# Three norms take their root after the transposition, and layer 1 and the layer 0 MLP are reordered, in a four-layer conditioned transformer on 8 cores

## The diff under test

- Norms 2a, 2m and 3a: the centred tokens (for 3a the tokens themselves) are transposed while the root is computed. The root column is then broadcast and transposed into a second bank, and hT is the product of the two. The folding of the scales into the weights is gone; the scale is multiplied in on the transposed tokens (xa), which are kept in SBUF until the root is there.
- The roots of 1a and 2a move from GpSimd to ScalarE (logarithm and exponential), with the table loads and copies reordered around them.
- Layer 0's MLP adds the residual and the bias ahead of the up products, and the first up bias ahead of the attention's output product.
- Layer 1 spreads the maximum of k from a repeated column, without a diagonal; the maxima of q are spread by GpSimd, v is copied by VectorE, and bq1 is added by the exponential.
- Biases and shifts of layer 2's attention are added during the norm 1s; the shift of 2m goes through up2 as single columns. Nearly all keep_warm matmuls are gone. Load order and the order of layer 0's first modulation differ a little.

```diff
...
-ACT_ROOTS = ("0m", "2m")
+ACT_ROOTS = ("0m", "1a", "2a", "2m")
 GATED = (5, 6, 7, 0)
-FOLDED = [("2a", 3 * D), ("2m", F), ("3a", 3 * D)]
+SPREAD = ("2a", "2m", "3a")
+TURNED = {"2a": (2, 0), "2m": (7, 6), "3a": (6, 3)}
 ATTENTIONS = (0, 2, 3)
+Q_BANK = {0: 4, 2: 3, 3: 4}
...
-            root("1a")
+            pool.wait_ge(max_q_ready, 1)
+            nc.gpsimd.tensor_copy(neg_max_wide[:, :, :], neg_max_q[:, :, :].broadcast_to([T, H, HD])).then_inc(max_q_spread, 1)
...
+            root("0m")
             table("gelu_and_others")
             gelu(0)
+            table("natural_log_exp_and_others")
             copy_x("down", 0, "1a")
-            table("natural_log_exp_and_others")
...
+            root("1a")
...
+            nc.scalar.activation(hs[:, :], bank(0), ACT.Silu, scale=mod_a[:, n:n + 1], bias=mod_b[:, n:n + 1]).then_inc(hs_ready, 1)
+            table("natural_log_exp_and_others")
+            root("2a")
             copy_x("out", 1, "2a")
-            table("natural_log_exp_and_others")
-            copy_turned("2a")
...
             copy_x("out", 2, "2m")
+            root("2m")
...
+            def centre(which, src):
+                dve.wait_ge(var_ready, norm_no(which))
+                nc.vector.tensor_scalar(xhat[:, :], src, mv[:, 0:1], None, ALU.subtract).then_inc(xhat_ready, 1)
...
             def modulate(which):
+                n = NORMS.index(which)
+                if which in SPREAD:
+                    dve.wait_ge(mod_ready, mod_no(which))
+                    dve.wait_ge(centred, SPREAD.index(which) + 1)
+                    link(nc.vector.tensor_scalar(xa[:, :], bank(TURNED[which][0]), mod_a[:, n:n + 1], None, ALU.mult), (turned, norm_no(which)))
+                    nc.vector.tensor_tensor(hT[:, :], bank(TURNED[which][1]), xa[:, :], ALU.mult).then_inc(hT_ready, 1)
+                    return
...
+                nc.vector.scalar_tensor_tensor(diag_down0[:, :], ident, vcol("bdown0"), bank(5), ALU.mult, ALU.mult)\
+                    .then_inc(diag_down0_ready, 1)
...
                 dve.wait_ge(cond_done, done)
-                n = NORMS.index(which)
-                nc.vector.tensor_tensor(mod_b[:, n:n + 1], bank(b, 1, 0), vcol(f"bshift{which}"), ALU.add)
-                return nc.vector.tensor_scalar(mod_a[:, n:n + 1], bank(b, 1, D), vcol(f"bscale{which}"), 1.0, ALU.add, ALU.add)
+                nc.vector.tensor_scalar(mod_a[:, n:n + 1], bank(b, 1), vcol(f"bscale{which}"), 1.0, ALU.add, ALU.add)
+                dve.wait_ge(cond_done, done + 1)
+                return nc.vector.tensor_tensor(mod_b[:, n:n + 1], bank(b + 1, 1), vcol(f"bshift{which}"), ALU.add)
...
+            dve.wait_ge(lin_done, 1)
+            nc.vector.tensor_reduce(neg_max_k[:, :], bank(0), AX.X, ALU.max, negate=True).then_inc(max_k_ready, 1)
+            dve.wait_ge(lin_done, 2)
+            nc.vector.tensor_reduce(neg_max_q[:, :, 0], bank(1).rearrange("p (h d) -> p h d", d=HD), AX.X, ALU.max, negate=True)\
+                .then_inc(max_q_ready, 1)
+            dve.wait_ge(lin_done, 3)
+            nc.vector.tensor_copy(v_lin[:, :], bank(5)).then_inc(v_lin_ready, 1)
+            dve.wait_ge(cond_done, 5)
...
+            statistics("1s", y[:, :])
+            dve.wait_ge(c_spread, 1)
+            wait_weights(dve, "o1")
+            nc.vector.tensor_tensor(w_out1[:, :], wcol("o1"), bank(2), ALU.mult).then_inc(w_out1_ready, 1)
+            dve.wait_ge(cond_done, 6)
+            conditions(bank(6, 4 * WIDE).rearrange("p (n t) -> p n t", t=WIDE)[:, :, 0], "bcond2m", 4, 4).then_inc(cnd_ready, 1)
+            normalise("1s", y[:, :])
...
+            dve.wait_ge(sum_done, sum_no("out", 1))
+            statistics("2a", bank(STREAM))
+            centre("2a", bank(STREAM))
+            dve.wait_ge(up2_cols_done, 1)
+            nc.vector.tensor_tensor(up2_cols[:, :], bank(1, FC), vec[:, VCOL["bup2"]], ALU.add).then_inc(up2_cols_ready, 1)
+            modulate("2a")
             attention(2)
...
+            statistics("2m", bank(STREAM))
+            dve.wait_ge(x_ready, sum_no("out", 2))
+            centre("2m", x[:, :])
             modulate("2m")
...
+            squares_base("3a")
+            modulate("3a")
...
+            def centred_turn(which, src):
+                nc.tensor.transpose(bank(TURNED[which][0]), src, ident).then_inc(centred, 1)
+            def spread_root(which):
+                wait_root(pe, which)
+                nc.tensor.transpose(bank(TURNED[which][1]), rstd[:, :].broadcast_to([T, D]), ident).then_inc(turned, 1)
...
-                    pe.wait_ge(w_down0_ready, 1)
+                    pe.wait_ge(diag_down0_ready, 1)
                     mm(bank(STREAM), ones[:, :], diag_down0[:, :], start=False, stop=False)
                 elif (kind, layer) == ("out", 1):
-                    pe.wait_ge(bias_o1_ready, 1)
-                    per_column(STREAM, bias_o1[:, :], start=False)
+                    pass
...
+                elif layer == 2:
+                    mm(bank(6), shift_b, wv, start=False, stop=False)
+                    pe.wait_ge(mod_ready, mod_no("2m"))
+                    wait_weights(pe, "up2")
+                    for c in range(FC):
+                        if c == FC - 1:
+                            pe.wait_ge(xhat_ready, norm_no("2a"))
+                            centred_turn("2a", xhat[:, :])
+                        m = NORMS.index("2m")
+                        last = mm(bank(1, 1, c), wcol("up2", c), mod_b[:, m:m + 1])
+                    last.then_inc(up2_cols_done, 1)
+                    spread_root("2a")
+                else:
+                    pe.wait_ge(mod_ready, mod_no("3a"))
+                    wait_weights(pe, "q3")
+                    mm(bank(5), wk, shift_b, stop=False)
+                    mm(bank(7), wq, shift_b, stop=False)
...
+                    masks(range(1))
+                    pe.wait_ge(x_ready, sum_no("down", 2))
+                    centred_turn("3a", x[:, :])
+                    mm(bank(4), wq, shift_b, stop=False)
+                    masks(range(1, 2))
+                    spread_root("3a")
+                    masks(range(2, 3))
+                pe.wait_ge(hT_ready, hT_no(which))
...
                     last = mm(bank(6, at=D), vcol("bgate0a").broadcast_to([128, T]), ident, start=False)
+                elif layer == 3:
+                    last = mm(bank(6), shift_b, wv, start=False)
...
                 if layer == 0:
+                    per_feature(0, "bup0", 0)
...
+                    turn("0m")
+                    add_x("down", 0)
+                else:
+                    for c in range(2):
+                        mm(bank(c), ident, up2_cols[:, c:c + 1].broadcast_to([128, T]), stop=False)
+                    pe.wait_ge(xhat_ready, norm_no("2m"))
+                    centred_turn("2m", xhat[:, :])
+                    for c in range(2, FC):
+                        mm(bank(c), ident, up2_cols[:, c:c + 1].broadcast_to([128, T]), stop=False)
+                    spread_root("2m")
...
                 pe.wait_ge(hT_ready, hT_no(f"{layer}m"))
+                wait_weights(pe, f"up{layer}")
+                for c in range(FC):
+                    mm(bank(c), wcol(f"up{layer}", c), hT[:, :], start=False).then_inc(up_done, 1)
+                wait_weights(pe, f"down{layer}")
                 if layer == 0:
...
+                    pe.wait_ge(w_down0_ready, 1)
...
-            turn("1a", IDLE["norm", 1, "a"])
+            turn("1a")
+            per_column(2, vcol("bk1"))
+            per_column(5, vcol("bv1"))
...
             mm(bank(1), hT[:, :], wcol("q1"), start=False).then_inc(lin_done, 1)
+            mm(bank(2), hT[:, :], wcol("k1"), start=False, stop=False)
             mm(bank(5), hT[:, :], wcol("v1"), start=False).then_inc(lin_done, 1)
...
             pe.wait_ge(max_k_ready, 1)
-            mm(bank(2), ones[:, :], diag_max_k[:, :], start=False).then_inc(lin_done, 1)
-            pe.wait_ge(max_q_ready, 1)
-            mm(bank(3), neg_max_wide[:, :, :].rearrange("p h d -> p (h d)"), ident, start=False).then_inc(lin_done, 1)
-            pe.wait_ge(lin_copied, 2)
+            mm(bank(2), neg_max_k[:, :].broadcast_to([D, T]), ident_r[:, :], start=False).then_inc(lin_done, 1)
+            mm(bank(3), wcol("q1"), hT[:, :], stop=False)
+            pe.wait_ge(max_q_spread, 1)
+            mm(bank(3), neg_max_wide[:, :, :].rearrange("p h d -> p (h d)"), ident_r[:, :], start=False).then_inc(lin_done, 1)
...
+            pe.wait_ge(v_lin_ready, 1)
...
+            mm(bank(2), vcol("c").broadcast_to([128, T]), ident).then_inc(c_spread, 1)
+            condition(6, 0, "cond2m")
+            condition(6, 2, "cond3", last=True)
+            pe.wait_ge(bias_o1_ready, 1)
+            per_column(STREAM, bias_o1[:, :], start=False)
...
+            per_feature(7, "bq2")
+            pe.wait_ge(mod_ready, mod_no("2a"))
+            wait_weights(pe, "q2")
+            mm(bank(7), wcol("q2"), shift_2a, start=False, stop=False)
```

(192 more changed lines are left out.)

85 lines of the change are left out of this document (26 added, 59 removed).

## What the kernel has to compute

```python
# x: 8 x 128 tokens x 128 features; 16 heads of 8; c: 8 x 128 conditions; everything fp32
def layer0(x, c):                                   # grouped K/V heads (4)
    sh1, sc1, g1, sh2, sc2, g2 = split(silu(c) @ wc.T + bc, 6)
    x = x + g1 * softmax_attention(ln(x) * (1 + sc1) + sh1) @ wo.T
    return x + g2 * (gelu((ln(x) * (1 + sc2) + sh2) @ w1.T + b1) @ w2.T + b2)
def layer1(x, c):                                   # linear attention
    xn = ln(x) * g + b
    q, k, v = xn @ Wq + bq, xn @ Wk + bk, xn @ Wv + bv
    q, k = softmax(q, over features of a head), softmax(k, over tokens)
    y = q @ (k.T @ v)                               # per head
    scale, shift = split(silu(c) @ emb_W + emb_b, 2)
    return x + c * (silu((ln(y) * sn_g + sn_b) * (1 + scale) + shift) @ out_W + out_b)
def layer2(x, c):                                   # ln with weights, shift and scale from c @ wt + bt
    x = x + softmax_attention(modulate(ln(x), c)) @ wo + bo
    return x + gelu(modulate(ln(x), c) @ w1 + b1) @ w2 + b2
def layer3(x, c, mask):                             # rms norm, masked keys, gated MLP
    x = x + masked_attention(adaln(x, c)) @ proj_w.T + proj_b
    return x + (silu(h1) * h2) @ w2.T + b2          # h1, h2 = split(adaln(x, c) @ w1.T + b1)
out = layer3(layer2(layer1(layer0(x, c), c), c), c, mask)
```

## The kernel as it stood

| | before |
|---|---|
| median of 3 runs | 66.15 us |
| profiled execution, and its span on the slowest core | 66.26 us, 64.5 us |
| spans of the 8 cores | 63.8 to 64.5 us |
| mean granted TensorE clock, each core | 1.000 |
| PE busy, PE weight loads | 57.8 us (90%), 44.0 us (68%) |
| ScalarE, VectorE, GpSimd busy | 31.6 us (49%), 26.6 us (41%), 9.3 us (14%) |
| chain that ended last: PE, issue, DVE, DMA, GpSimd, ACT | 52%, 19%, 9%, 6%, 6%, 2% |

### Profiler output for the unedited kernel

The page is one execution under the profiler, slowest core; times in us unless marked ns, Lnnn a source line. Parts: engine busy times, 40 slices in busy tenths (PEclk is TensorE's granted clock), DMA queues, the critical chain, the costliest instruction groups (busy, mean ns, idle before and its releaser), DMA issues.

```text
span 64.5 us, 1372 instructions; the slowest of 8 cores (63.8 to 64.5 us)
## 1 busy us (share of the span) xinstructions
PE 57.8 (90%) x545; PEld 44.0 (68%) x548; DVE 26.6 (41%) x78; ACT 31.6 (49%) x75; POOL 9.3 (14%) x32
## 2 busy tenths in 40 slices
PE   5997799999899969997998999999979999998950
PEld 1316565978689958944855598899666495876940
DVE  0032679205662364554327990331017960114520
ACT  2556061941961805702745096097585077950610
POOL 3317000200000344036810000000020000030000
DMA  0958189899998000000000000000000000000001
GB/s 0 100 117 222 35 178 176 205 292 277 304 314 313 22 0 0 0 10 5 0 0 0 5 0 0 10 0 0 0 0 0 0 0 10 0 0 0 0 0 41
DMA packets 2342, 4.25 MB, mean 66 GB/s; under 512 B 416, under 2 KB 1184, under 8 KB 2336
## 3 DMA queue, kind: packets, MB, share of 16 engines
q1 hardware_dynamic: 2160, 4.14, 25.3%
q10 hardware_dynamic: 144, 0.03, 0.2%
q0 software_dynamic: 32, 0.00, 0.0%
HBM read 4.10 MB, written 0.07 MB: 65 GB/s over the span
## 4 chain that ended last, share of the span: by engine, by line
PE 52%; issue 19%; DVE 9%; DMA 6%; POOL 6%; ACT 2%; POOLq 1%; SPq 1%; DVEq 0%
PE psum L614 50%; DMA w<-weights 6%; DVE hT L495 3%; POOL rstd L278 3%; PE psum L632 2%; DVE xhat L475 1%; DVE k_round L517 1%; DVE bn L462 1%; POOLq L89 1%; POOL mod_a L321 1%; ACT square L374 1%; SPq L258 1%; POOL mod_a L291 1%; ACT std L382 0%; DVE y L587 0%
## 5 line engine op out<-in xcount | busy, mean ns | idle before, releaser
L278 POOL TENSOR_TENSOR rstd<-base,minus_half 128x1 f32<-128x1 f32 x6 | 3.4, 558 | 39.7 <-DVE base L457 24.4
L614 PE MATMUL psum<-const-bfloat16-1.0 128*128 128x512 bf16 x21 | 7.4, 485 | 0.8 <-PEq L956 0.8
L526 DVE TENSOR_REDUCE neg_max<-psum 128x4 fp32r<-128x512 f32 x12 | 7.5, 684 | 0.7 <-PE psum L614 0.5
L614 PEld LDWEIGHTS psum<-ident_r,neg_max 128*128 128x128 f32 x48 | 5.8, 189 | 2.3 <-DVE neg_max L526 1.5
L614 PE MATMUL psum<-ident_r,neg_max 128*128 128x128 f32 x48 | 6.3, 281 | 0.0
L361 ACT ACTIVATE probsT<-psum 128x512 f32<-128x512 f32 x8 | 4.1, 602 | 3.7 <-PE psum L614 3.7
L614 PE MATMUL psum<-hT,w 128*128 128x128 f32 x34 | 5.0, 287 | 1.0 <-DVE hT L495 0.9
L614 PEld LDWEIGHTS psum<-hT,w 128*128 128x128 f32 x34 | 4.2, 191 | 2.1 <-DVE hT L495 2.1
L614 PE MATMUL psum<-vec,const 128*128 128x128 f32 x34 | 5.2, 277 | 0.0
L377 ACT ACTIVATE x<-psum 128x128 f32<-128x128 f32 x7 | 1.9, 275 | 6.7 <-DVE bn L462 5.5
L614 PEld LDWEIGHTS psum<-const-bfloat16-1.0 128*128 128x128 bf16 x24 | 2.8, 120 | 3.1 <-issue 2.7
(11 more groups left out here) (130 smaller groups left out, 101.9 us busy)
## 6 DMA issues: line engine op xcount, KB each, us to landing
w<-weights SPq DMA_DIRECT2D x3, 512.0 KB, 9.3
w<-weights SPq DMA_DIRECT2D x3, 256.0 KB, 5.8
w<-weights SPq DMA_DIRECT2D x2, 384.0 KB, 9.3
w<-weights SPq DMA_DIRECT2D x1, 320.0 KB, 4.0
w<-weights SPq DMA_DIRECT2D x1, 192.0 KB, 4.8
const<-constants SPq DMA_DIRECT2D x1, 136.0 KB, 3.2
w<-weights SPq DMA_DIRECT2D x1, 128.0 KB, 4.0
const<-constants SPq DMA_DIRECT2D x1, 68.0 KB, 3.8
```

Of the source, the lines that this page charges most:

```text
L278: nc.gpsimd.tensor_tensor(rstd[:, :], base[:, :], minus_half[:, :], ALU.pow).then_inc(rstd_ready, 1)
L526: nc.vector.tensor_reduce(neg_max[:, g * NI:(g + 1) * NI], bank(g, BANK).rearrange("p (i k) -> p i k", i=NI), AX.X, ALU.max, negate=True). ...
L614: return nc.tensor.matmul(out, lhsT, rhs, start=start, stop=stop)
```

## Forecast, written ahead of the run

The prediction took one chain of short dependent instructions to bound the kernel. Gains of 2.55 us less 0.1 us for new waits gave 66.15 - 2.45 = 63.7 us, range 63.0 to 64.5 us.

## Measured

Slower: a run takes 3.3% more time than it did.

The changed kernel took 68.21 us (68.04 to 68.69, 4 runs), the kernel before 66.17 us beside it: a ratio of 1.033 (95% interval 1.022 to 1.043), slower by 2.04 us. The ratio is taken from two further executions, 68.71 and 67.92 us, in which both dies fared alike. In each of the six executions at least five cores of the changed kernel had a mean granted clock of 0.97 or less, on both dies; the kernel before, on the same chip, stayed at full clock, so the lower clock belongs to the change.

What follows compares the result with a forecast made beforehand.

Steps and rivals of the forecast that it cites:

- seven gains of 2.55 us: Whole kernel: 0.45 + 0.1 + 0.5 + 0.75 + 0.35 + 0.3 + 0.1 us, from layer 0's MLP to norm 3a.
- 0.1 us for new waits: Norm 1s: PE's fuller order was expected to bring new waits, taken off the gains as 0.1 us.
- the one on the granted clock: PE without keep_warm matmuls: biases now in those gaps were said to speak against a fall from 2.4 to 1.2 GHz.
- the strongest way to the other side: Layer 2's attention: clock halved over half of PE's 7.94 us adds 3.97 us, ending at 67.7 us; slower given 0.04.
- the first modulation: Layer 0's first modulation, in the order scale, shift, was to give 0.1 us.
- moving the residual and the bias ahead of the up products: Layer 0's MLP: these additions fit into the wait for hT and no longer hold PE, giving 0.45 us.
- the root of 1a on ScalarE: Norm 1a: only about 0.1 us gained, since the table load must end before the copy of x.
- centring, turn and scaling run beside the root: Norms 2m and 3a: xhat's 0.35 and 0.29 us with a semaphore hop leave the chain, gaining 0.35 and 0.3 us.
- the ScalarE root: Norm 2a: root ready near 32.05 us, then only spreading and one multiplication; products start about 0.75 us sooner.
- the other 0.35 us of the forecast: Norm 2a, part of the 0.75 us: xhat of 0.35 us and a turn would no longer follow the root.
- the forecast of 0.3 us: Norm 3a: xhat's 0.29 us with a semaphore hop leaves the chain, gaining 0.3 us.
- the diagonal's 0.30 us: Layer 1: the diagonal and a second pass go; with v copied elsewhere and the warm matmul gone, 0.5 us.

## Looking back

### Why the prediction was wrong

**What was forecast.** 63.7 us, the sum of seven gains of 2.55 us less 0.1 us for new waits, with a 4% chance of slower. Measured were 68.21 us. The step that failed is the one on the granted clock: the biases and shifts that now fill TensorE's gaps were taken to hold it. The prediction named the fall as the strongest way to the other side, put it in layer 2's attention and priced it at 3.97 us, near the 4.23 us that it took; what it had wrong was the chance. With the clock held the change measures 64.31 to 64.38 us, so 0.6 to 0.7 us of the miss lie in the gains and 3.8 to 3.9 us in the clock.

**The main cause.** The change takes two warm matmuls and eight 128-column shift passes out of norm 2a and puts eight single-column passes there. TensorE then does little in that norm: these eight passes, two transpositions, then 0.81 us of nothing. On six of eight cores of the profiled execution the granted clock falls from 2.4 to 1.2 GHz 1.1 to 1.5 us behind that gap. It stays low for 10.2 us, and from the first k product of layer 2 to the end of its attention the slowest core needs 12.38 us where a core at full clock needs 8.15 us: 4.23 us lost. Three warm matmuls put into that gap alone brought the kernel from 68.21 to 64.38 us. Making the eight passes 128 columns wide, with a gap of 0.88 us left in place, brought it to 64.31 us. Against the 66.09 us of the kernel before, both show the change's own gain of 1.7 to 1.8 us. Either one suffices, so the cause is too little work in the whole of norm 2a and not one instruction. Taking only the ten warm matmuls that the change removes out of the kernel before cost 1.7 us there (67.78 us), by a fall behind gaps of 1.30 and 0.64 us in the norm 1s. Why two cores with the same rows and the same gap kept their clock no run shows. By the Trainium skill, "TensorE: Matmul & The Clock Gate", section "What's actually happening", the throttled state is the default and activity releases it, in two states only. The traces agree on the two states, with granted clocks of 1.00 and 0.50; on the release they agree less well, as the clock stayed at 0.50 for 10.2 us in which TensorE was busy nearly throughout.

**What misled.** In norm 1s the biases do fill the gap: from 26.2 to 28.4 us the changed kernel's TensorE rows follow on one another, at a clock of 1.00. In 2a the kernel before had eight 128-column shift passes and two warm matmuls (timeline of its slowest core):

```profile
31.73 0.83 PE L614 MATMUL psum<-mod_b,w 128*128 128x128 f32 x6
...
32.40 0.39 PE L614 MATMUL psum<-w,mod_b 128*128 128x128 f32 x2
...
33.06 0.60 PE L614 MATMUL psum<-const-bfloat16-1.0 128*128 128x512 bf16 x2
```

The change puts single-column passes there and leaves the wait for hT empty. The profile counts a pass of one column as busy nearly as a wide one: six take 0.73 us, six wide ones 0.83 us. Yet with the one the clock fell and with the other it held, so busy time alone doesn't tell the two kernels apart.

**The gains, term by term,** from stage to stage on a core at full clock (core 5 of the changed kernel) against the slowest core before:

| stage | before | after | gained | forecast |
|---|---|---|---|---|
| hT of layer 0's MLP to xhat of 1a | 17.49 to 21.86 | 16.80 to 20.78 | 0.39 us | 0.55 us |
| xhat of 1a to statistics of 2a | 21.86 to 30.75 | 20.78 to 28.86 | 0.81 us | 0.5 us |
| statistics of 2a to k products | 30.75 to 33.59 | 28.86 to 31.24 | 0.46 us | 0.75 us |
| k products to statistics of 2m | 33.59 to 41.62 | 31.24 to 39.39 | -0.12 us | 0 |
| statistics of 2m to up products | 41.62 to 43.98 | 39.39 to 41.64 | 0.11 us | 0.35 us |
| up products to the squares of 3a | 43.98 to 45.99 | 41.64 to 43.76 | -0.11 us | 0 |
| squares of 3a to k products | 45.99 to 48.25 | 43.76 to 45.71 | 0.31 us | 0.3 us |

They sum to 1.85 us, less than the forecast 2.45 us for these stages, and lie near the 1.8 us that the kernel with 128-column passes gained. The 0.1 us forecast for the first modulation lies outside the table and wasn't measured by itself: the hT of layer 0's MLP starts at 16.88 to 17.49 us on the eight cores before and at 16.57 to 17.17 us after, some 0.3 us sooner, where the cores of one execution differ by 0.6 us.

- Layer 0's MLP: moving the residual and the bias ahead of the up products was right and gave 0.42 us of its 0.45 us, from hT to the statistics (17.49 to 20.49 us before, 16.80 to 19.38 us after). The step that failed is the root of 1a on ScalarE: from the statistics to xhat it lost 0.03 us (1.37 us before, 1.40 us after) where 0.1 us was forecast, as a table load now sits on the chain. First the kernel before, then core 5 of the changed kernel:

```profile
20.49 0.30 DVE L462 BATCH_NORM_STATS2 bn<-psum 128x6 f32<-128x128 f32 x1 [1.61 <-PE psum L614]
...
21.86 0.34 DVE L475 TENSOR_SCALAR xhat<-x,mv,rstd 128x128 f32<-128x128 f32 x1 [0.67 <-POOL rstd L278]
```

```profile
17.79 0.95 ACT L388 ACTIVATE hid<-psum 128x128 f32<-128x128 f32 x4 [0.55 <-PE psum L622]
...
18.75 1.28 ACT L402 ACT_TABLE_LOAD   x1
...
19.38 0.30 DVE L449 BATCH_NORM_STATS2 bn<-psum 128x6 f32<-128x128 f32 x1 [1.19 <-PE psum L622]
...
20.05 0.28 ACT L373 ACTIVATE x<-psum 128x128 f32<-128x128 f32 x1
...
20.78 0.35 DVE L470 TENSOR_SCALAR xhat<-x,mv,rstd 128x128 f32<-128x128 f32 x1 [0.88 <-ACT rstd L382]
```

  The statistics are read by 19.68 us, and the copy of x, on which the root and xhat wait, starts only behind the load, at 20.05 us. The Trainium skill, "ScalarE: Activation LUTs", section "What ACT_TABLE_LOAD costs", adds a drain of 1.38 us to the load's 1.28 us. Here the load takes 1.28 us, starts 0.01 us behind the gelu and is followed 0.02 us later by the copy, so no such drain is on this chain, and the measurement decides.
- Norm 2m: the step "centring, turn and scaling run beside the root" was wrong in size. They take 0.7 us longer than the root. Core 5 of the changed kernel:

```profile
40.27 0.20 ACT L382 ACTIVATE rstd<-std 128x1 f32<-128x1 f32 x1
...
40.54 0.61 PE L622 MATMUL psum<-up_cols,const 128*128 128x128 f32 x4
40.82 0.35 DVE L482 TENSOR_SCALAR xa<-psum,mod_a 128x128 f32<-128x128 f32 x1 [0.50 <-PE psum L643]
40.99 0.27 PE L648 MATMUL psum<-const,rstd 128*128 128x128 f32 x1
...
41.30 0.29 DVE L483 TENSOR_TENSOR hT<-psum,xa 128x128 f32<-128x128 f32 x1
```

  The root is there at 40.47 us, its transposition waits for the bias products until 40.99 us, and the scaling ends at 41.17 us.
- Norm 2a: the ScalarE root was right and came 1.19 us behind the start of the statistics, in place of 1.70 us, a gain of 0.51 us where 0.40 us were forecast. Of the other 0.35 us of the forecast nothing came: from the root to the k products it is 1.19 us after and 1.14 us before, since the scaling waits for the addition of the columns and then stands where xhat and its transposition stood.
- Norm 3a: here, where the tokens are turned without statistics, the forecast of 0.3 us was met.
- Layer 1 and the norm 1s gave 0.81 us and not 0.5 us. Both the diagonal's 0.30 us and the warm matmul left the chain: from hT to the start of y it is 4.41 us before and 3.73 us after. A further 0.20 us came between xhat and hT, where the transposition no longer waits behind bias products. TensorE waited 0.15 us for GpSimd's spreading of q's maxima (0.29 us), beside the exponential of k and not on the chain.

### What to carry to other kernels

Before filler matmuls are taken out, go through the engine's rows of each norm and ask what is left there: how wide the products are, and for how long nothing follows. A narrow product costs TensorE nearly the time of a wide one here (0.73 against 0.83 us for six), so narrowing bought next to nothing and, with the gap behind it, cost the clock. When the mean granted clock is under 1.00 on some cores, compare a core at full clock with one that isn't, stage by stage: that parts the change's own gain from what the clock took.

### What was unexpected on the hardware

- The same program, in one execution, lost its clock on some cores and not on others: two of eight cores stayed at 1.000, and the fallen ones were spread over both dies. In the six executions none to three cores stayed at 0.99 or more, and not the same ones.
- The clock fell 1.1 to 1.5 us after the end of the 0.81 us gap, when TensorE was busy again. It stayed low for about 10.2 us under nearly full busy time in layer 2's attention, and for some 3 us on most cores, 6.8 us on one, in the kernel before without its warm matmuls. Why the one lasts longer wasn't tried.
- Six passes with one column took 0.73 us, six with 128 columns 0.83 us.
- Exchanging two VectorE instructions left the engine idle for 0.52 us with no cause that the trace shows.
